# Multiplications by zero ahead of the first products of seven dense stages

## The diff under test

A helper multiplies a tile of zeros into a bank of PSUM that nothing reads before it is written anew. TensorE's program calls it ahead of its first wait in five stages, and twice in attention_out, behind the transposes. No wait stands between the fillers, and none waits for them.

```diff
+def filler(pe, cx, bank, count):
+    for _ in range(count):
+        pe.matmul(cx.ps[:, bank, :], cx.zero_r[:, 0:P], cx.zero_r[:], start=True, stop=True)
...
# attention_out
         transposes(pe, cx, att, CT, sem["att"], sem["tr"])
+        filler(pe, cx, 4, 6)
         split.tensor(pe, 0, CT, s_mm=sem["wo"])
...
         transposes(pe, cx, z, CT, n1.s_out, sem["tr2"])
+        filler(pe, cx, 4, 5)
         pe.wait_ge(sem["zT"], CT)
         split.tensor(pe, CT, 3 * CT, s_mm=sem["h"])
...
# gat (run twice)
+        filler(pe, cx, 7, 5)
         if x_in is not None:
             pe.wait_ge(sem["xT"], kt)
         split.tensor(pe, 0, 2 * kt, s_mm=sem["mm"])
...
# gat_out
+        filler(pe, cx, 7, 5)
         split.tensor(pe, 0, HT, s_mm=s_mm)
...
# residual_layer
+        filler(pe, cx, 7, 5)
         pe.wait_ge(sem["xT"], CT)
         split.tensor(pe, 0, n1, s_mm=sem["h"])
...
# edge_mlp
+        filler(pe, cx, 7, 5)
         pe.wait_ge(sem["xT"], CT)
         split.tensor(pe, 0, 2 * CT, s_mm=sem["mm"])
...
# edge_mlp_out
+        filler(pe, cx, 3, 5)
         split.tensor(pe, 0, CT, s_mm=sem["mm"])
```

## The computation

```python
x = _layernorm(x + L0(x))   # sparse attention over the edges, then silu(z @ W1 + b1) @ W2
x = _layernorm(x + L1(x))   # two GAT layers, 512 -> 4*256 -> 4*256, then h @ Wfc + bfc
x = _layernorm(x + L2(x))   # x + relu(concat(x, mean edge_attr) @ W1 + b1) @ W2
x = _layernorm(x + L3(x))   # mish MLP on [x[src], x[dst], edge_attr] per edge, segment sum,
                            # mish(concat(x, agg) @ W3 + b3) @ W4 + b4, norm
```

## Baseline

| | |
|---|---|
| median of 3 executions | 1157.42 us (1151.81 to 1158.68) |
| the profiled execution's own time | 1162.06 us |
| its span in the profile | 1160.0 us |
| TensorE matmul busy | 965.3 us (83%), 4321 instructions |
| VectorE busy | 760.1 us (66%) |
| ScalarE busy | 628.7 us (54%) |
| GpSimd busy | 436.9 us (38%) |
| mean granted TensorE clock | 0.921 |

### Its profile

How to read it: one execution, slowest core, us unless ns; L and a number is a source line. 1 busy time by engine, 2 the same in 40 slices (tenths; PEclk the granted TensorE clock), 3 DMA queues, 4 the chain that set the end, 5 groups by cost and what they waited for, 6 DMA issues and landing times. The chain is left out here.

```text
span 1160.0 us, 12876 instructions
## 1 busy us (share of the span) xinstructions
PE 965.3 (83%) x4321; PEld 747.6 (64%) x4324; DVE 760.1 (66%) x1473; ACT 628.7 (54%) x820; POOL 436.9 (38%) x360
## 2 busy tenths in 40 slices
PE   2977878899679688798876897789999999999953
PEld 2745366555457577686765676567877887787742
DVE  6575964565356568448856455557787788788656
ACT  2464366111135346544642443588889888889551
POOL 5775777777100000000000000665666666663020
PEclk9988988799879897999898898889999999999986
DMA  6178156966500150000022205788877877783010
GB/s 217 41 267 313 32 180 210 326 195 190 139 1 0 44 211 1 16 22 1 1 97 75 82 1 191 141 165 217 161 137 148 163 148 136 150 162 54 0 28 36
DMA packets 60847, 136.27 MB, mean 117 GB/s; under 512 B 17280, under 2 KB 17280, under 8 KB 58112
## 3 DMA queue, kind: packets, MB, share of 16 engines
q0 software_dynamic: 28320, 52.54, 24.7%
q1 hardware_dynamic: 29840, 77.89, 19.0%
q10 hardware_dynamic: 2640, 5.24, 1.3%
HBM read 105.60 MB, written 30.05 MB: 117 GB/s over the span
## 5 line engine op out<-in xcount | busy, mean ns | idle before, releaser
L1660 POOL DMA_INDIRECT wB<-xa_dram,src_i x64 | 112.5, 1757 | 517.7 <-DMA xa_dram<-xab 430.8
L186 PE MATMUL ps<-parts 128*128 128x512 f32 x792 | 198.5, 412 | 42.1 <-DVE parts L173 40.8
L186 PEld LDWEIGHTS ps<-parts 128*128 128x128 f32 x792 | 157.2, 201 | 82.9 <-DVE parts L173 25.8
L1821 PE MATMUL ps<-oh,m_hl 128*128 128x512 f32 x512 | 124.8, 396 | 1.1 <-DVE m_hl L1735 1.1
L1669 POOL DMA_INDIRECT wB<-xb_dram,dst_i x64 | 105.0, 1640 | 23.5 <-issue 19.2
L1821 PEld LDWEIGHTS ps<-oh,m_hl 128*128 128x128 f32 x512 | 93.9, 188 | 20.6 <-DVE m_hl L1735 2.0
L143 PE MATMUL ps<-W2h,hh 128*128 128x512 f32 x256 | 102.0, 398 | 3.1 <-DVE hl L1724 3.1
L143 PE MATMUL ps<-W2h,hl 128*128 128x512 f32 x256 | 101.3, 396 | 0.0
L143 PE MATMUL ps<-W2l,hh 128*128 128x512 f32 x256 | 101.3, 396 | 0.0
L854 PE MATMUL ps<-xT,local_f 128*128 128x512 f32 x140 | 78.9, 654 | 6.0 <-DVE xT L690 5.7
L605 POOL DMA_INDIRECT s<-s_dram,pair_i x70 | 71.3, 1018 | 30.5 <-issue 21.0
(11 more groups left out here) (350 smaller groups left out, 2053.3 us busy)
## 6 DMA issues: line engine op xcount, KB each, us to landing
ec_dram<-ec SPq DMA_DIRECT2D x16, 1024.0 KB, 4.4
wB<-ec_dram SPq DMA_DIRECT2D x32, 512.0 KB, 6.7
s_dram<-wB SPq DMA_DIRECT2D x4, 2048.0 KB, 7.6
wB<-in_L_gnn_W_dram SPq DMA_DIRECT2D x4, 2048.0 KB, 13.6
wA<-in_L_gnn_W_dram SPq DMA_DIRECT2D x2, 2048.0 KB, 9.9
wB<-in_L_gnn_W_dram SPq DMA_DIRECT2D x1, 4096.0 KB, 14.9
wA<-in_L_gnn_W_dram SPq DMA_DIRECT2D x3, 1024.0 KB, 10.9
wA<-in_L_gnn_Wfc_dram SPq DMA_DIRECT2D x1, 2048.0 KB, 19.7
```

Source lines behind the costliest of these rows:

```text
L186: m = pe.matmul(self.ps[:, bank + n, :], a[:, i % 2, 0, cols], b[:, i % 2, 1, :], start=first and j == 0, stop=last and j == 2)
L1660: pool.indirect_dma_start(g[:, k % G, u, :], None, st["xa_dram"], Offset(ap=cx.src_i[:, B * k + u:B * k + u + 1], axis=0), compute_op=ALU. ...
L1821: m = pe.matmul(ps[:, 4 + c, :], a[:, 1 - r, u, c * P:(c + 1) * P], oh[:, 1 - r, u, :], start=False, stop=False)
```

## A guess before measuring

The prediction took TensorE to bound each dense stage, with stages beginning at half clock. Gains of 1.5 + 2.5 + 1 = 5 us gave 1157.4 - 5 = 1152.4; it predicted 1152.5 us, range 1143 to 1160.

## Measured

Run time went down by 0.62%.

| | before | after |
|---|---|---|
| median of 18 executions | 1157.2 us (1151.81 to 1160.59) | 1151.2 us (1145.4 to 1154.85) |
| ratio | | 0.9938, 95% interval 0.9924 to 0.9953 |
| the profiled execution's own time | 1162.06 us | 1152.03 us |
| its span | 1160.0 us | 1150.0 us |
| TensorE matmul busy, instructions | 965.3 us, 4321 | 969.2 us, 4365 |

The change takes 6.0 us off, 0.6%. TensorE is busy 3.9 us longer, and the kernel is shorter all the same: the added work stands in gaps where TensorE waited.

What follows compares the result with a forecast made beforehand.

Steps and rivals of the forecast that it cites:

- the third term of its sum: The 1 us entered for perhaps one or two more places, unnamed, where the clock would hold.
- TensorE bounds these stages, and half speed is the loss: Dense stages: matmuls 0.216 us apart at full clock; stages begin at clock 0.50, costing near 17.5 us, 1.5% of the kernel.
- The price: Loss per stage against 37 products in 8 us: 3.2 and 2.8 us, gat_out 1.6, feed-forward 3.3, last stage up to 2.2.
- A short burst need not hold the clock: Five fillers take 1.1 us at full clock; most stages stay unchanged, as about 3 us of idling precedes them in the second layer.
- It holds where filler and neighbouring work nearly touch: Clock held in the last stage, feed-forward block, perhaps one or two more places: 5 us gained, the rest unchanged.
- 1.5 + 2.5 + 1 = 5 us: Expected gain: last stage 1.5, feed-forward block 2.5, perhaps one or two more places 1.
- The fillers cost the path nothing: Five fillers, 1.1 us at full clock or 2.2 at half, fit between barrier and first operand, adding nothing.
- If every fall went, 1140: Best case: no stage where the change acts begins at half speed; kernel at 1140 us.
- the 17.5 forecast: All that half speed costs where the change acts, near 17.5 us, with three unpriced places put at 1.5 each.
- The strongest other side: A burst only moves the clock's fall into first products, four stages at 2 us each: 1165 us; no separate chance given.

## Review

### Why the prediction was right

The forecast was 1152.5 us (1143 to 1160) against 1157.4 before; the kernel took 1151.2 us against 1157.2. The main cause of the gain is that in three of eight places the multiplications by zero kept TensorE's granted clock from falling between the work ahead and the real products; there 35 products start in the first 8 us instead of 28, 24 and 26. That is 27 products at 0.216 us each, 5.8 us of the 6.0 measured. The mechanism was forecast. The range also held 1157, the time without any gain, so what bears the forecast out is the counts by place and not the total alone; and the third term of its sum, 1 us for "one or two more" places, was a guess.

- **TensorE bounds these stages, and half speed is the loss.** Right. Before the change the first 8 us of the eight stages hold 22 to 29 products at a mean clock of 0.61 to 0.82. With fillers in the three places only, the kernel took 1152.14 us (0.9947), which is all of the gain. The price was a little high in one respect: it took 37 products in 8 us (0.216 us each) as the pace from the start. In the three places that gained, 35 started in 8 us at full clock; the feed-forward block's 48 products took 11.16 us and not 10.4, so half speed had cost it 2.6 us and not 3.3.
- **A short burst need not hold the clock.** Right. Five places with five fillers kept their counts: 24, 23, 29, 28, 28 products after, 24, 22, 29, 28, 29 before. With fillers there alone the kernel took 1157.8 us against 1158.7, a ratio of 0.9984 (0.9966 to 1.0001). Without fillers these counts differ by up to 7 from profile to profile, so the counts alone are weak evidence. The time is stronger, and so is that none of the five began at full clock in either kernel with five fillers there.
- **It holds where filler and neighbouring work nearly touch: the last stage, the feed-forward block, perhaps one or two more.** Right as to the places, and the one more was the output product of attention_out. "Nearly touch" fits loosely: the feed-forward block held through 2.40 us of idling behind its fillers, and the first gat, with 0.95 us ahead and 2.06 behind, did not. The 48 products took 11.19 us instead of 13.55 in the last stage, 11.16 instead of 13.72 in the feed-forward block, 11.21 instead of 12.76 in the output product. The forecast had 1.5 + 2.5 + 1 = 5 us for these, and they give 2.4 + 2.6 + 1.55 = 6.5 in this pair of profiles. The last stage was the term most under-sized: the prediction read up to 2.2 us of loss from its first 24 products and then entered 1.5.
- **The fillers cost the path nothing.** Right for five of them: in the profile TensorE still idles 0.59 us or more for the first operand behind them. It stops being true when they are made long: with 9 and 15 of them the second gat and edge_mlp began 0.9 and 1.75 us later.
- **If every fall went, 1140.** Too low as far as was tested. With fillers that last until the products, seven of eight places began at 1.00, and the kernel took 1148.08 us; the ratio of 0.9900 is a gain of 11.6 us, about 6 short of the 17.5 forecast. The late starts are 2.65 of these 6, and the second gat's rest of half speed (33 products, 4 short of 37) is 0.9. The rest was not traced, but all of the 17.5 was priced from one profiled execution, which was slower than the median (1162.06 against 1157.2): the second gat, with 22 products in it, had 29 in another kernel with the very same code there.
- **The strongest other side, that the fall only moves into the first products (1165).** It did not come. In the profile no stage had more than one product fewer than before.

That it is the multiplying, and not the added instructions, was shown by fillers of 16 columns instead of 512 in the three places: 1159.59 us (1.0004, 0.9987 to 1.0021), and 28, 22 and 29 products in 8 us again. Over all profiles the two groups do not meet: the three places had 35 products in each of the three kernels with 512-column fillers there, and 22 to 29 in each of the three without.

What the fillers do is keep the clock up. Ahead of the feed-forward block it rose from 0.50 to 1.00 in the last transposes, both with wide fillers (0.2 us before the first of them) and with narrow ones; behind the wide ones it stayed at 1.00, and behind the narrow ones it fell again 0.5 us before the first product. The Trainium skill says in "TensorE: Matmul & The Clock Gate", section "What's actually happening", that the throttled state is the default and activity releases it. At this place the trace agrees: the clock went from 0.50 to 1.00 while TensorE worked on the transposes.

### What to carry to other kernels

Where one engine bounds a stage and its granted clock is below 1.00 at the stage's start, count products per microsecond there, not busy time: that count is what a filler can win back. Put the filler directly behind the last real work and give it enough columns to last until shortly before the first real product. In the profile of the full change five or six matmuls of 512 columns won 1.5 to 2.6 us where 1.2 to 2.4 us of idling were left ahead of and behind them together, and nothing where 2.9 to 5.4 us were; eight places of one execution make no threshold. Then look for the first place where the filler itself runs at half speed and outlasts the first operand, because there it pushes the products back, as it did by 1.75 us in edge_mlp. And look for gaps inside a stage too: the second 48 products of the last stage stand behind 9.6 us of idling in every kernel here, no filler was put there, and they took 13.4 to 14.1 us, where the first 48 took 11.2 with fillers ahead of them.

### What the runs showed of the hardware

- Operands of zero count as activity: with fillers of zeros in the last stage's gap the clock was 1.00 in the next 8 us, where it had been 0.79, and it was 0.80 with fillers of 16 columns.
- A fall of the clock can come late, in work that has begun again. In the kernel before, the last stage's gap was 2.99 us, and the clock fell 1.2 us after its products had started.
- The same gap does not always bring a fall, and not for as long. Behind 3.30 us of idling with identical code in the gap, the transposes of z took 3.65, 3.36, 3.52 and 3.31 us in four profiles and 1.94 in two. The second gat without fillers had 22, 23 and 29 products in its first 8 us in three kernels. A single profile of such a place is therefore weak evidence, and executions of one kernel spread over 9 us (1145.4 to 1154.85). The Trainium skill's "TensorE: Matmul & The Clock Gate", section "What's actually happening", calls the window of activity free-running and not reset by a kernel's start. These differences fit that, but no run here moved one stage in time alone to test it.
- The same fillers behind the same idling fared differently in two stages of one execution. Nine fillers behind 3.01 us of idling in the second gat took 3.11 us, and the clock fell 1.3 us after the first began; nine behind 3.00 us in gat_out took 2.31, and it did not fall.
